# New instruction orders for all five engines of a fused four-layer graph network

## The diff under test

The five step lists (transfers, TensorE, ScalarE, VectorE, GpSimd) are replaced in all three phases; the steps themselves, their semaphores, their operands and the buffers stay. In TensorE's opening the clock-holding products change from 16, 24 and 10 to 14, 19, 23, 8, 7 and 4, and the turn of adj moves ahead of the first rows of s2. The loop body starts at another place of the cycle: TensorE's now begins with gates of state 0 (formerly at the end of the body), and GpSimd's `x0_lo` of sample 1 moves from the early middle to the end, for the group of its own turn. The diff, cut to the loop bodies and TensorE's opening:

```diff
--- TensorE, loop body
@@ -735,42 +734,46 @@
                     def at(lag, step, *which):
                         step(turn - lag, *which)
 
+                    at(2, gate_u3_hi, 0, 0)
+                    at(2, gate_u3_lo, 0, 0)
+                    at(2, gate_r, 0, 0)
+                    at(3, aggregate, 1, 2, adj)
+                    at(3, gate_u3_lo, 1, 2)
                     at(2, gate_z, 0, 0)
-                    at(3, gate_u3_lo, 1, 2)
+                    at(3, gate_r, 1, 2)
+                    at(3, candidate_a, 1, 2)
                     at(2, candidate_rh_hi, 0, 0)
-                    at(3, gate_r, 1, 2)
                     at(2, candidate_rh_lo, 0, 0)
                     at(2, l2_aggregate, 1, adj)
-                    at(3, candidate_a, 1, 2)
                     at(3, gate_z, 1, 2)
-                    at(2, gate_u3_hi, 0, 1)
+                    at(3, candidate_rh_hi, 1, 2)
+                    at(3, candidate_rh_lo, 1, 2)
+                    at(0, l0_s2_rows, 0)
                     at(2, h_to_N, 0, 0)
                     at(2, l2_out, 1)
-                    at(3, candidate_rh_hi, 1, 2)
-                    at(0, l0_s2_rows, 0)
-                    at(3, candidate_rh_lo, 1, 2)
+                    at(2, gate_u3_hi, 0, 1)
+                    at(2, gate_u3_lo, 0, 1)
                     at(2, aggregate, 0, 1, adj)
                     at(1, l1_y, 0)
                     at(1, l0_attend, 1)
-                    at(2, gate_u3_lo, 0, 1)
+                    at(2, gate_r, 0, 1)
                     at(1, l1_v, 0)
-                    at(2, gate_r, 0, 1)
+                    at(2, gate_z, 0, 1)
                     at(1, l0_project, 1)
                     at(1, l1_relation, 0)
-                    at(2, gate_z, 0, 1)
...
--- TensorE, opening
 
-            turn_wa(); l0_s2_rows(0, 0); turn_matrix("adjT"); l0_s2_rows(0, 1); turn_matrix("gqk")
-            turn_matrix("wv"); hold_clock(pF[1], 16); l0_turn(0, 0); l0_turn(0, 1); l0_attend(0, 0); turn_matrix("u3"); turn_matrix("w4")
-            l0_attend(0, 1); l0_project(0, 0); l0_project(0, 1); hold_clock_after("adjT", pA[0], 24); x1_to_T(0, 0); l0_s2_rows(1, 0); turn_flags()
-            l1_y(0, 0); hold_clock(pA[0], 10); l1_v(0, 0); turn_matrix("w34"); l0_s2_rows(1, 1); l1_relation(0, 0); x1_to_T(0, 1)
-            turn_matrix("w5"); l1_turn_rel(0, 0); l1_y(0, 1); l1_out(0, 0); turn_matrix("u5"); l1_v(0, 1)
+            turn_wa(); turn_matrix("adjT"); hold_clock(pF[1], 14); l0_s2_rows(0, 0); hold_clock(pF[1], 19); l0_s2_rows(0, 1); turn_matrix("gqk")
+            turn_matrix("wv"); hold_clock(pF[1], 23); l0_turn(0, 0); turn_matrix("u3"); hold_clock(pF[1], 8); l0_attend(0, 0); hold_clock(pF[1], 7); l0_turn(0, 1); l0_project(0, 0)
+            hold_clock(pF[1], 4); l0_attend(0, 1); turn_matrix("w4"); turn_flags(); turn_matrix("w34"); l0_project(0, 1); x1_to_T(0, 0)
+            turn_matrix("w5"); l0_s2_rows(1, 0); l1_y(0, 0); l1_v(0, 0); l0_s2_rows(1, 1); x1_to_T(0, 1)
+            l1_relation(0, 0); l1_y(0, 1); l1_turn_rel(0, 0); turn_matrix("u5"); l1_out(0, 0); l1_v(0, 1)
             l0_attend(1, 0); l1_relation(0, 1); l0_project(1, 0)
 
...
--- VectorE, loop body
@@ -1617,135 +1618,137 @@
                 def at(lag, step, *which):
                     step(turn - lag, *which)
 
+                at(2, take_x3_lo, 0)
+                at(2, stats, 1, 1)
+                at(1, l0_diagonal, 1)
+                at(3, hN_lo, 1, 1)
+                at(1, stats0, 0)
+                at(1, p_blocks, 1)
+                at(3, a_lo, 1, 2)
                 at(2, reset, 0, 0)
-                at(3, hT_lo, 1, 1)
-                at(3, a_lo, 1, 2)
+                at(3, residual3, 0)
+                at(1, x1_blocks, 0)
                 at(2, rh_lo, 0, 0)
                 at(2, l2_x_lo, 1)
-                at(1, x1_blocks, 0)
+                at(2, kept, 0, 0)
+                at(3, reset, 1, 2)
                 at(0, l0_s, 0)
-                at(2, kept, 0, 0)
                 at(2, h_gain, 0, 0)
+                at(3, rh_lo, 1, 2)
                 at(2, h_new, 0, 0)
...
--- GpSimd, loop body
@@ -1854,34 +1857,35 @@
                 def at(lag, step, *which):
                     step(turn - lag, *which)
 
+                at(2, rstd1_of, 1)
                 at(1, rstd0_of, 0)
-                at(0, l0_s1x, 0)
                 at(2, add_bias2, 1)
                 at(3, rstd3_of, 0)
-                at(1, x0_lo, 1)
+                at(0, l0_s1x, 0)
                 at(2, rstd2_of, 1)
                 at(2, take_x3_lo, 1)
                 at(1, l1_rel_lo, 0)
                 at(1, rnorm, 0)
                 at(1, rstd0_of, 1)
                 at(1, rstd1_of, 0)
+                at(1, add_bias2, 0)
+                at(0, x0_lo, 0)
+                at(3, rstd3_of, 1)
+                at(1, rstd2_of, 0)
                 at(0, l0_s1x, 1)
-                at(1, add_bias2, 0)
-                at(3, rstd3_of, 1)
-                at(0, x0_lo, 0)
-                at(1, rstd2_of, 0)
                 at(1, take_x3_lo, 0)
                 at(1, l1_rel_lo, 1)
                 at(1, rnorm, 1)
-                at(1, rstd1_of, 1)
+                at(0, x0_lo, 1)
...
```

More of the change, by code:

```diff
@@ L393, in merged @@
                 at(0, load_x, 0)
+                at(3, keep_x3, 1)
+                at(3, h_regroup, 0)
+                at(1, p_out, 1)
+                at(1, x1_out, 0)
+                at(1, p_regroup, 1)
+                at(1, x1_regroup, 0)
                 at(4, store, 1)
-                at(1, x1_out, 0)
-                at(1, x1_regroup, 0)
+                at(3, h_out, 1)
                 at(2, x3_out, 1)
                 at(2, x3_regroup, 1)
-                at(3, h_out, 1)
+                at(3, h_regroup, 1)
@@ L678, in first_turns @@
                 def first_turns():
[L680 to L714, removed]
@@ L715, in first_turns @@
-                    aggregate(1, 1, 2, adj); l1_y(3, 0); l0_s2_rows(4, 0); candidate_rh_hi(2, 0, 0)
-                    gate_u3_lo(1, 1, 2); l0_s2_rows(4, 1); candidate_rh_lo(2, 0, 0); gate_r(1, 1, 2); l1_v(3, 0)
-                    h_to_N(2, 0, 0); candidate_a(1, 1, 2); gate_z(1, 1, 2); candidate_rh_hi(1, 1, 2)
-                    candidate_rh_lo(1, 1, 2); aggregate(2, 0, 1, adj); l1_relation(3, 0); gate_u3_hi(2, 0, 1)
-                    gate_u3_lo(2, 0, 1); gate_r(2, 0, 1); candidate_a(2, 0, 1); gate_z(2, 0, 1); l1_turn_rel(3, 0)
@@ L720, in first_turns @@
-                    aggregate(2, 1, 0, adj); candidate_rh_hi(2, 0, 1); candidate_rh_lo(2, 0, 1); l1_out(3, 0)
-                    candidate_a(2, 1, 0); h_to_N(2, 0, 1); gate_u3_hi(2, 1, 0); gate_u3_lo(2, 1, 0); gate_r(2, 1, 0)
-                    gate_u3_hi(2, 0, 2); aggregate(2, 0, 2, adj); l1_y(3, 1); gate_z(2, 1, 0)
-                    candidate_rh_hi(2, 1, 0); l2_aggregate(3, 0, adj); candidate_rh_lo(2, 1, 0); gate_u3_lo(2, 0, 2)
-                    gate_r(2, 0, 2); l2_out(3, 0); l0_attend(4, 0); l1_v(3, 1); gate_z(2, 0, 2); h_to_N(2, 1, 0)
@@ L725, in first_turns @@
-                    candidate_a(2, 0, 2); candidate_rh_hi(2, 0, 2); candidate_rh_lo(2, 0, 2)
-                    aggregate(2, 1, 1, adj); l1_relation(3, 1); l0_project(4, 0); gate_u3_hi(2, 1, 1)
-                    gate_u3_lo(2, 1, 1); gate_r(2, 1, 1); candidate_a(2, 1, 1); aggregate(3, 0, 0, adj)
-                    l1_turn_rel(3, 1); gate_z(2, 1, 1); candidate_rh_hi(2, 1, 1); candidate_rh_lo(2, 1, 1)
-                    l1_out(3, 1); candidate_a(3, 0, 0); gate_u3_hi(3, 0, 0); h_to_N(2, 1, 1); gate_u3_lo(3, 0, 0)
@@ L730, in first_turns @@
-                    gate_r(3, 0, 0); gate_u3_hi(2, 1, 2); aggregate(2, 1, 2, adj)
+                    l1_turn_rel(0, 1); l2_aggregate(0, 0, adj); l2_out(0, 0); l1_out(0, 1); x3_to_T(0, 0)
+                    l0_s2_rows(2, 0); gate_u3_hi(0, 0, 0); aggregate(0, 0, 0, adj); l0_attend(1, 1)
+                    gate_u3_lo(0, 0, 0); gate_r(0, 0, 0); l0_project(1, 1); gate_z(0, 0, 0); candidate_a(0, 0, 0)
+                    candidate_rh_hi(0, 0, 0); candidate_rh_lo(0, 0, 0); l2_aggregate(0, 1, adj); l1_y(1, 0)
@@ new lines, in first_turns @@
+                    l2_out(0, 1); h_to_N(0, 0, 0); l1_v(1, 0); gate_u3_hi(0, 0, 1); aggregate(0, 0, 1, adj)
+                    l1_relation(1, 0); gate_u3_lo(0, 0, 1); gate_r(0, 0, 1); candidate_a(0, 0, 1); x3_to_T(0, 1)
+                    gate_z(0, 0, 1); l1_turn_rel(1, 0); aggregate(0, 1, 0, adj); gate_u3_hi(0, 1, 0)
+                    candidate_rh_hi(0, 0, 1); candidate_rh_lo(0, 0, 1); gate_u3_lo(0, 1, 0); l1_out(1, 0)
+                    gate_r(0, 1, 0); h_to_N(0, 0, 1); candidate_a(0, 1, 0); gate_u3_hi(0, 0, 2)
@@ new lines, in first_turns @@
+                    aggregate(0, 0, 2, adj); gate_z(0, 1, 0); gate_u3_lo(0, 0, 2); gate_r(0, 0, 2)
+                    candidate_rh_hi(0, 1, 0); candidate_rh_lo(0, 1, 0); candidate_a(0, 0, 2); l0_s2_rows(2, 1)
```

(138 more changed lines are left out.)

543 lines of the change are left out of this document (267 added, 276 removed).

## The computation

```python
def L0(x, W, a, beta, mask):
    h = x @ W
    s1, s2 = h @ a[:F, 0], h @ a[F:, 0]
    e = leaky_relu(s1[:, :, None] + s2[:, None, :], negative_slope=0.2) * mask
    return elu(softmax(e, axis=2) @ h + beta * h)

def L1(x, adj, Wq, Wk, Wv):
    rel = adj.T * ((x @ Wq.T) @ (x @ Wk.T).swapaxes(1, 2))
    return (rel / norm(rel, axis=2, keepdims=True)) @ (x @ Wv.T)

def L2(x, adj, weight, bias):          # norm_adj = adj / sqrt(deg_i * deg_j)
    return norm_adj @ (x @ weight) + bias

def L3(x, adj, ...):                   # three steps of a gated update
    h = x
    for _ in range(3):
        a = adj @ h
        av = concatenate([a, a], axis=-1)
        z = sigmoid(lin(av, w3) + lin(h, u3))
        r = sigmoid(lin(av, w4) + lin(h, u3))
        hv = tanh(lin(av, w5) + lin(r * h, u5))
        h = (1 - z) * h + z * hv
    return h

for layer in (L0, L1, L2, L3):
    x = layernorm(x + layer(x, ...))
```

## Where the time went without the edit

| | |
|---|---|
| time, median of 3 | 1262.13 us (1262.03 to 1264.35) |
| the profiled execution | 1261.35 us, span 1259.5 us |
| TensorE products | 1204.4 us busy (96%), x10043 |
| VectorE | 1103.2 us (88%), x2589 |
| ScalarE | 878.4 us (70%), x1997 |
| GpSimd | 449.0 us (36%), x714 |
| chain that ended last | PE 70%, DVE 16%, ACT 6%, issue 4%, DMA 3% |

### One profiled run, no edit

One profiled execution on the slowest core, in us unless ns is written; L12 is line 12 of the kernel. 1 busy time (PEld: TensorE's weight loads), 2 busy tenths in 40 slices (PEclk: granted clock), 3 DMA queues, 4 the chain that ended last, 5 costly groups with the idle time before them and its releaser, 6 DMA issues.

```text
span 1259.5 us, 29245 instructions
## 1 busy us (share of the span) xinstructions
PE 1204.4 (96%) x10043; PEld 1186.4 (94%) x10043; DVE 1103.2 (88%) x2589; ACT 878.4 (70%) x1997; POOL 449.0 (36%) x714
## 2 busy tenths in 40 slices
PE   5889999999999999999999999999999999999986
PEld 4779999999999999999999999999999999999985
DVE  6888899988989999998999999999998999987765
ACT  4667767776776777777676777777677777776654
POOL 1333334233344334334443433343433334332311
PEclk9999999999999999999999999999999999999998
DMA  4213442425443434535343453534444253443230
GB/s 150 51 35 52 84 77 51 84 52 102 79 91 58 91 58 85 92 66 100 57 83 60 92 92 57 93 59 88 70 92 84 50 100 58 80 88 51 51 68 27
DMA packets 528261, 93.03 MB, mean 74 GB/s; under 512 B 504400, under 2 KB 523344, under 8 KB 528208
## 3 DMA queue, kind: packets, MB, share of 16 engines
q1 hardware_dynamic: 528208, 92.33, 39.3%
HBM read 44.05 MB, written 39.85 MB: 67 GB/s over the span
## 4 chain that ended last, share of the span: by engine, by line
PE 70%; DVE 16%; ACT 6%; issue 4%; DMA 3%; SPq 1%; POOL 0%; ACTq 0%; DVEq 0%; POOLq 0%
PE relation L443 18%; PE gates L443 14%; PE aggregate L443 12%; PE attention L443 7%; PE gates L632 6%; PE aggregate L661 5%; PE aggregate L668 3%; PE gates L639 3%; PE aggregate L462 2%; DVE hT L1528 2%; DVE E L1371 2%; DVE E L1357 2%; DVE rhs_lo L1329 1%; DMA x_kept<-hv 1%; DVE hv L1523 1%
## 5 line engine op out<-in xcount | busy, mean ns | idle before, releaser
L443 PE MATMUL gates<-aT_hi,w_hi 128*128 128x256 f32 x768 | 218.8, 285 | 3.1 <-DVE aT_lo L1329 2.9
L443 PE MATMUL gates<-aT_lo,w_hi 128*128 128x256 f32 x768 | 214.6, 279 | 0.0
L443 PE MATMUL gates<-aT_hi,w_lo 128*128 128x256 f32 x768 | 214.3, 279 | 0.0
L1779 POOL TENSOR_TENSOR ln<-mv,minus_one 128x2 f32<-128x2 f32 x128 | 45.3, 354 | 340.5 <-DVE mv L1338 338.0
L443 PEld LDWEIGHTS gates<-aT_hi,w_hi 128*128 128x128 f32 x768 | 144.5, 188 | 4.4 <-issue 3.0
L443 PEld LDWEIGHTS gates<-aT_lo,w_hi 128*128 128x128 f32 x768 | 144.5, 188 | 0.0
L443 PEld LDWEIGHTS gates<-aT_hi,w_lo 128*128 128x128 f32 x768 | 144.3, 188 | 0.0
L1039 ACT ACTIVATE tr<-gates,br 128x256 f32<-128x256 f32 x192 | 80.3, 472 | 43.9 <-PE gates L443 43.9
L1055 ACT ACTIVATE hv<-aggregate,bh 128x256 f32<-128x256 f32 x192 | 80.5, 474 | 41.1 <-PE aggregate L668 40.7
L443 PE MATMUL aggregate<-aT_hi,w_hi 128*128 128x256 f32 x384 | 107.7, 280 | 0.0
L443 PE MATMUL aggregate<-aT_lo,w_hi 128*128 128x256 f32 x384 | 107.3, 279 | 0.0
(11 more groups left out here) (210 smaller groups left out, 4582.6 us busy)
## 6 DMA issues: line engine op xcount, KB each, us to landing
X<-in_x_dram SPq DMA_DIRECT2D x32, 256.0 KB, 2.9
XR<-XH SPq DMA_DIRECT2D x32, 256.0 KB, 3.1
out_dram<-YO SPq DMA_DIRECT2D x32, 256.0 KB, 3.4
p_kept<-E SPq DMA_DIRECT2D x30, 256.0 KB, 3.3
...
```

The lines of the kernel that those rows point to most:

```text
L443: mm = pe.matmul(o, l, r, start=start and j == 0, stop=stop and j == len(terms) - 1, skip_group_check=True)
L1779: pool.tensor_tensor(small[:, 2, :], means[:, :, 0], minus_one[:, :], ALU.mult).then_inc(ready, 1)
```

## On the chip

Run time went up by 1.0%.

The changed kernel takes 1276.42 us (median of 3 runs, 1274.4 to 1276.88) where the kernel before took 1262.13 us. The ratio is 1.0103, 95% interval 1.008 to 1.0127: slower by about 1%, 14.3 us by the medians and 13.1 us between the profiled spans (1259.5 and 1272.6 us).

What follows compares the result with a forecast made beforehand. TensorE was taken to bound the kernel where most of the change acts. From 1262.1 us, 0.2 (low parts), 1.5 (loop waits) and 2.0 (opening) were taken off, giving 1258.4 us, range 1249.0 to 1269.0.

Steps and rivals of the forecast that it cites:

- cheaper low parts of P and of x1: VectorE: low part of x1 from SBUF 719 ns, of P 681; 1.1 us over 30 calls, yield put at 0 to 0.5 us.
- a stretched operation counts only where TensorE waits for it: VectorE, GpSimd and ScalarE have slack where TensorE bounds the kernel, so VectorE's stretched operations count only at TensorE's waits; no size.
- the loop would get 1.5 us of TensorE's waiting back: Loop, 160 to 1190 us: of TensorE's waits, 6.1 us for low r*h and 3.7 us for high h, 1.5 us returns.
- the strongest rival: Loop: two new 0.5 us TensorE waits in each of 11 turns, 11 us, ending at 1271.1 us; slower by over 0.2%: 0.29.
- the opening would give 2 us: Opening: adj turned while waiting, 75 clock-holding products in place of 50 (3.0 us if none falls into a wait); gain 2 us.
- the last turns would be even: Last turns: gain 0, since the chain through last candidate, new state and last norm is the same.

## Looking back

### Why the prediction was wrong

**The main cause.** The new order of GpSimd puts its low part of x of sample 0 (1.74 us) straight behind its bias addition (1.56 us), at the moment when VectorE comes to two operations that each read two tensors from SBUF: the last layer's residual, YO<-YO,XR, and hs_lo<-X. Here hs_lo is the low part of the scaled x of the third layer. Each stands still until the GpSimd operation beside it is done (1.78 us in place of 0.68, and 1.91 in place of 0.87 for the pair). The new state hT of sample 1 is four operations behind, and TensorE waits 0.945 us for it in each of 11 turns. With GpSimd's low part of x of sample 0 cut to 2 columns in the changed kernel and every order kept, this wait vanished, the turn fell from 75.35 to 74.30 us, which is that of the kernel before, and the time from 1276.4 to 1263.2 us. The same cut, with the bias addition too, gained nothing measurable in the kernel before (1261.3 us beside 1262.3 us). The 11 longer turns are 11.5 of the 13.1 us between the two profiled spans; the other 1.6 us arise ahead of the loop's steady part, as told below.

**That cheaper low parts of P and of x1, which VectorE makes from SBUF, are worth at most 0.5 us: right, in size.** They went from 681 and 719 ns to 703 and 733 ns, so no time was saved on them at all. The prediction priced only their difference of 38 ns a call, and had no term for where GpSimd's long operations would come to lie. The collisions of VectorE with GpSimd did not become fewer: they moved, in part to operations that had been free. In the kernel before, the residual took 682 ns; in the changed one it takes 1577 ns on average over 30 calls, 27 us more of VectorE's time.

**That a stretched operation counts only where TensorE waits for it: right.** With the residual as long as ever but hs_lo free, the kernel took 1263.2 us. The residual's stretch is not harmless beside that of hs_lo, though: the two are 2.14 us together and the wait 0.945 us, so about 1.19 us of slack stand ahead of hT (an estimate from these rows), which either stretch alone would not fill. No run freed the residual alone. The kernel before had a stretch that reached TensorE too. Once a turn one hT starts during a bias addition of GpSimd and takes 1.68 us; ScalarE waits 0.81 us for it before it makes the high part of h, and TensorE waits 0.26 us for that (no run took this stretch alone away):

```profile
602.25 1.82 POOL L1833 TENSOR_TENSOR XB<-X,bias_r 128x512 f32<-128x512 f32 x1
602.95 1.68 DVE L1528 SCALAR_TENSOR_TENSOR hT<-keep,hv 128x512 f32<-128x512 f32 x1
604.66 0.63 ACT L875 ACTIVATE hTs_hi<-hT 128x512 fp32r<-128x512 f32 x1 [0.81 <-DVE hT L1528]
605.34 0.38 PE L632 MATMUL gates<-hTs_hi,u_hi 128*128 128x256 f32 x1 [0.26 <-ACT hTs_hi L875]
```

The new orders did remove this one (no hT of the changed kernel takes over 0.71 us), and it is one of the old waits in the sum below.

**That the loop would get 1.5 us of TensorE's waiting back: wrong, and this is the step that failed.** The loop lost 11.5 us. The prediction took the balance of steps moved apart and steps brought closer to be a gain, and left out what GpSimd's two long operations would do to the VectorE operations they come to lie beside. The old waits, 0.26 us for the high part of h and 0.46 us for the low part of r*h in a turn, did go, all but 0.15 us. New ones of 0.945 us and 0.66 us came, so a turn idles 1.76 us in place of 0.72, and 1.04 us in each turn is the whole of the 75.35 - 74.30 us. The diff of GpSimd's list showed the two long operations side by side, and the time line of before would have shown which operations of VectorE stand near them. The case named as the strongest rival, two new waits of 0.5 us in each of 11 turns, is near what took place: the new waits were 0.945 and 0.66 us, and the opening gave nothing. That its 11 us come so close to the 11.5 us is luck in part, as it put both new waits too low and the end of the old ones at nothing.

**That the opening would give 2 us: wrong.** TensorE was busy for 55.7 us of the first 80 in place of 53.4, but with the granted clock at 0.83 in place of 0.96 from 40 to 80 us. At the mask of the relation of group 3 both kernels stood at 248 us; at that of group 4 the changed one was 1.6 us late. Between 40 and 80 us the changed kernel has two stretches at the lower clock: the granted clock was 0.66 from 45 to 51 us, behind waits of 2.8 and 1.2 us, and 0.50 from 71 to 72 us, behind one of 3.5 us for the input of the last layer; the longest wait of the kernel before from 40 to 110 us was 1.9 us. All 75 clock-holding products, in place of 50, had run by 28 us, ahead of these gaps. What fewer or later ones would have given was not tried. By the mask of group 3 this was made good, and the 1.6 us fall between that mask and the next, where TensorE waited 1.7 us in place of 0.6.

**That the last turns would be even: about right.** From the mask of the last group to the end both kernels take 86 us.

**The second wait, for the squares of the norm.** It is real, 0.66 us a turn, and comes from ScalarE doing a tanh pair of 0.83 us first. The loss does not need it: with GpSimd's two operations of sample 0 shortened it still stood, and the turn took 74.16 us, no more than the 74.30 us before. Swapping the two steps of ScalarE in the changed kernel removed it and made the kernel 35 us slower, 1311.2 us: the later tanh let VectorE's hv start 0.11 us after GpSimd's low part of x, it took 1.73 us in place of 0.69, TensorE stood for 2.36 us a turn, of which the longer hv accounts for 1.04 us and the later tanh itself for part of the rest, and behind that gap its clock was at half, 1.2 GHz, for 1.8 us.

The Trainium skill, page "SBUF — State Buffer", section "Who interferes with whom", says that a VectorE instruction with two SBUF inputs and a GpSimd instruction that reads SBUF exclude each other, and that whichever issues first keeps the other blocked to its end. The traces agree: the residual, begun during the bias addition, took 1.78 us, and GpSimd's low part of x, begun during that residual, took 1.74 us where most of its calls outside such operations take 1.27 to 1.31 us.
